# First FFN of an eight-core adaLN block: another order for the preparation of the tables, tile 1's filter, the last W1 products and the routers

## The edit

Mean and U norms of the preparation move from banks A, B to C, D. Between their products TensorE now does tile 1's latent product (`pe_lat`), its syndrome (`pe_syn`), weight (`pe_ws`) and the first half of its filter (`pe_conv(1, 0)`), all ahead of W2 group 1; the second half follows that group. The W1 pairs 12 to 15, which stood between the routers and the syndrome's steps, stand together after it. Tile 0's routers stand on either side of W2 group 2, and tile 1's transposes of `h2k`, its first router and tile 2's transposes come ahead of W2 group 3, which is split in two halves around the transposes of `zk`; tile 1's second router is last. VectorE and ScalarE are reordered to match; gamma's broadcast row lies in `h2k` instead of `tmp`, is loaded after tile 2's x, and the moments for tile 1's router have a place of their own.

```diff
-    gambc = tmp[:]
+    gambc = h2k.ap().bitcast(F32).rearrange("p a b -> p (a b)")
...
-    junk = qsb.ap().bitcast(BF16)
+    junk = hls.ap().bitcast(BF16)[:, 0, :]
...
         pool.dma_start(out=vg.ap().rearrange("p k d -> p (k d)"), in_=vh[:]).then_inc(S["v_d"], 16)
+        x_load(pool, 2)
+        pool.wait_ge(S["xn_c"], 3)
         pool.dma_start(out=gambc, in_=AP(gamh, 0, [[0, 128], [1, E]])).then_inc(S["gam_d"], 16)
-        x_load(pool, 2)
         for l in range(4, 16):
...
         pe_h1(pe, 1)
         for p in range(8, 12):
             pe_w1(pe, 0, p)
-        pe_prep(pe)
+        pe_lat(pe, 1)
+        pe_prep_router(pe)
+        pe_syn(pe, 1)
+        pe_prep_mean(pe)
+        pe_ws(pe, 1)
+        pe_prep_usq(pe, 0, 4)
+        pe_conv(pe, 1, 0)
+        pe_prep_usq(pe, 4, 8)
         pe_w2(pe, 0, 1)
+        pe_conv(pe, 1, 1)
+        for p in range(12, 16):
+            pe_w1(pe, 0, p)
         pe_route(pe, 0, 0)
-        pe_w1(pe, 0, 12)
+        pe_w2(pe, 0, 2)
         pe_route(pe, 0, 1)
-        pe_w1(pe, 0, 13)
-        pe_lat(pe, 1)
-        pe_w1(pe, 0, 14)
-        pe_syn(pe, 1)
-        pe_w1(pe, 0, 15)
-        pe_ws(pe, 1)
-        pe_conv(pe, 1, 0)
-        pe_w2(pe, 0, 2)
-        pe_conv(pe, 1, 1)
+        pe_h2(pe, 1)
+        pe_route(pe, 1, 0)
+        pe_h1(pe, 2)
+        pe_w2(pe, 0, 3, (0, 2))
         pe.wait_ge(S["z_c"], 2)
-        pe.wait_ge(S["gelu"], 16)
+        pe.wait_ge(S["h1_c"], 6)
         for g in range(2):
             for c in range(4):
                 mm = pe.transpose(tpb[2][:, 4 * g + c, :], zk[:, g, 128 * c:128 * (c + 1)], idb[:])
         mm.then_inc(S["zk_mm"], 1)
-        pe_h1(pe, 2)
-        pe_w2(pe, 0, 3)
-        pe_h2(pe, 1)
-        pe_route(pe, 1, 0)
+        pe_w2(pe, 0, 3, (2, 4))
         pe_route(pe, 1, 1)
         pe_dyn(pe, 0)
...
                 pe.wait_ge(S["h2t_c"], 2)
-            if t == 2 and g == 1:
-                pe.wait_ge(S["zt_c"], 1)
+            if t == 2:
+                pe.wait_ge(S["h2t_c"], 4)
...
-            pe.wait_ge(S["pq_c"], 2 * t + 2)
+            if t:
+                pe.wait_ge(S["gelu"], 16)
+            else:
+                pe.wait_ge(S["pq_c"], 2)
             pe.wait_ge(S["h2_c"], 2 * t + g + 1)
             for c in range(8):
-                mm = pe.transpose(tpb[g][:, c, :], h2k[:, g, 128 * c:128 * (c + 1)], idb[:])
+                mm = pe.transpose(tpb[2 * t + g][:, c, :], h2k[:, g, 128 * c:128 * (c + 1)], idb[:])
...
-    def pe_prep(pe):
+    def pe_prep_router(pe):
...
-        pe.wait_ge(S["h1_c"], 4)
+        pe.wait_ge(S["gelu"], 11)
         for c in range(8):
-            pe.matmul(bA, lnbc[:, c:c + 1].to_broadcast([128, 128]), wgc[:, c, :], start=(c == 0), stop=False)
-        pe.matmul(bA, onef[0:1, :], rbr, start=False, stop=True).then_inc(S["cnr_mm"], 1)
+            pe.matmul(bC, lnbc[:, c:c + 1].to_broadcast([128, 128]), wgc[:, c, :], start=(c == 0), stop=False)
+        pe.matmul(bC, onef[0:1, :], rbr, start=False, stop=True).then_inc(S["cnr_mm"], 1)
+
+    def pe_prep_mean(pe):
+        pe.wait_ge(S["gelu"], 12)
         for c in range(8):
             pe.wait_ge(S["wg_c"], c + 1)
-            mm = pe.matmul(bB, oneb[:], wgc[:, c, :], start=(c == 0), stop=(c == 7))
+            mm = pe.matmul(bD, oneb[:], wgc[:, c, :], start=(c == 0), stop=(c == 7))
         mm.then_inc(S["mean_mm"], 1)
+
+    def pe_prep_usq(pe, c0, c1):
         pe.wait_ge(S["cnr_c"], 1)
-        for c in range(8):
+        for c in range(c0, c1):
             pe.wait_ge(S["usq"], c + 1)
-            pe.matmul(bA, onef[:], rsb[:, c % 2, :], start=(c == 0), stop=(c == 7)).then_inc(S["usq_mm"], 1)
+            pe.matmul(bC, onef[:], rsb[:, c % 2, :], start=(c == 0), stop=(c == 7)).then_inc(S["usq_mm"], 1)
...
             elif n == 1:
-                pe.wait_ge(S["hl_c"], 2)
+                pe.wait_ge(S["h1_c"], 4)
...
             if g == 0:
                 pe.wait_ge(S["wgc_c"], 1)
                 pe.wait_ge(S["ut_c"], 1)
-                pe.wait_ge(S["mean_c"], 1)
+                pe.wait_ge(S["pq_c"], 4)
             else:
                 pe.wait_ge(S["clip_c"], 1)
                 pe.wait_ge(S["hl_c"], 1)
+        elif n == 1:
+            pe.wait_ge(S["h2t_c"], 4)
+            if g == 0:
+                pe.wait_ge(S["clip_c"], 2)
+                pe.wait_ge(S["hl_c"], 2)
+            else:
+                pe.wait_ge(S["h1_c"], 6)
+                pe.wait_ge(S["zt_c"], 1)
...
             pe.wait_ge(S["gelu"], 16 * t + p - 1)
+            if t == 0 and p == 12:
+                pe.wait_ge(S["un_v"], 1)
+            if t == 0 and p == 13:
+                pe.wait_ge(S["mean_c"], 1)
...
-    def pe_w2(pe, t, w):
+    def pe_w2(pe, t, w, part=(0, 4)):
...
-        for i in range(4):
+        for i in range(*part):
...
     def v_first(v):
         v_norm1(v, 1)
-        v_prep(v)
         v_uv(v, 1)
+        v_bits(v, 1)
+        v_prep_router(v)
+        v_syn(v, 1)
+        v_corr(v, 1)
+        v_prep_mean(v)
+        v_x2(v, 1, 0)
+        v_prep_unorm(v)
         v_norm1(v, 2)
+        v_prep_scale(v)
+        v_x2(v, 1, 1)
+        v_h2k(v, 1)
         v_clip(v, 0, 0)
         v_clip(v, 0, 1)
-        v_bits(v, 1)
-        v_syn(v, 1)
-        v_corr(v, 1)
+        v_h2stats(v, 1)
         v_top(v, 0)
         v.drain()
         v_z(v, 0)
-        v_x2(v, 1, 0)
-        v_x2(v, 1, 1)
-        v_h2(v, 1)
+        v.drain()
         v_clip(v, 1, 0)
         v_uv(v, 2)
         v_clip(v, 1, 1)
...
     def v_h2(v, n):
+        v_h2k(v, n)
+        if n == 0:
+            v_gate(v, 5, "row_gb", "gate_gb")
+        v_h2stats(v, n)
+
+    def v_h2stats(v, n):
+        v_moments(v, 2 + (n == 1), lambda g: h2k[:, g, :])
+
+    def v_h2k(v, n):
         v.drain()
...
-        if n == 0:
-            v_gate(v, 5, "row_gb", "gate_gb")
-        v_moments(v, 2, lambda g: h2k[:, g, :])
...
-        v.scalar_tensor_tensor(rsb[:, g, :], b0, rst[:, 2, g:g + 1], cnrb[:], ALU.mult, ALU.add)
+        v.scalar_tensor_tensor(rsb[:, g, :], b0, rst[:, 2 + (n == 1), g:g + 1], cnrb[:], ALU.mult, ALU.add)
...
-    def v_prep(v):
+    def v_prep_router(v):
         v.wait_ge(S["cnr_mm"], 1)
...
-        v.tensor_copy(cnrb[:], bA).then_inc(S["cnr_c"], 1)
+        v.tensor_copy(cnrb[:], bC).then_inc(S["cnr_c"], 1)
+
+    def v_prep_mean(v):
         v.wait_ge(S["mean_c"], 1)
         v.drain()
...
+
+    def v_prep_unorm(v):
         v.wait_ge(S["usq_mm"], 8)
-        v.tensor_scalar(rsb[:, 0, :], bA, 1e-12, None, ALU.max).then_inc(S["un_v"], 1)
+        v.tensor_scalar(rsb[:, 0, :], bC, 1e-12, None, ALU.max).then_inc(S["un_v"], 1)
+
+    def v_prep_scale(v):
         v.wait_ge(S["vsq"], 4)
...
-        a_prep(act)
+        a_prep_usq(act, 0, 2)
+        act.wait_ge(S["mean_mm"], 1)
+        act.activation(hls[:, 1, :], bD, AF.Copy, scale=1.0 / E).then_inc(S["mean_c"], 1)
+        a_prep_usq(act, 2, 6)
+        a_qcopy(act, 1, 0)
+        a_prep_usq(act, 6, 8)
+        a_prep_norms(act)
+        a_qcopy(act, 1, 1)
+        for p in range(12, 16):
+            a_gelu(act, 0, p)
         a_hlcopy(act, 0, 0)
-        a_gelu(act, 0, 12)
         a_hlcopy(act, 0, 1)
-        for p in range(13, 16):
-            a_gelu(act, 0, p)
+        a_h2(act, 1)
         a_route(act, 0)
-        a_qcopy(act, 1, 0)
-        a_qcopy(act, 1, 1)
+        a_hlcopy(act, 1, 0)
+        a_h1(act, 2)
         act.wait_ge(S["zk_mm"], 1)
         act.activation(zt.ap().rearrange("p c (g i) -> p g c i", g=2), tpb[2].rearrange("p (g c) i -> p g c i", g=2),
                        AF.Copy).then_inc(S["zt_c"], 1)
-        a_h1(act, 2)
-        a_h2(act, 1)
-        a_hlcopy(act, 1, 0)
         a_hlcopy(act, 1, 1)
         a_route(act, 1)
...
-            act.activation(h2t[:, t % 2, :, 128 * g:128 * (g + 1)], tpb[g], AF.Copy).then_inc(S["h2t_c"], 1)
+            act.activation(h2t[:, t % 2, :, 128 * g:128 * (g + 1)], tpb[2 * t + g], AF.Copy).then_inc(S["h2t_c"], 1)
...
-    def a_prep(act):
+    def a_prep_usq(act, c0, c1):
         act.wait_ge(S["ut_d"], 16)
-        act.wait_ge(S["pq_c"], 2)
-        for c in range(8):
+        for c in range(c0, c1):
             if c >= 2:
                 act.wait_ge(S["usq_mm"], c - 1)
             act.activation(rsb[:, c % 2, :], ut[:, c, :], AF.Square).then_inc(S["usq"], 1)
-        act.wait_ge(S["mean_mm"], 1)
-        act.activation(hls[:, 1, :], bB, AF.Copy, scale=1.0 / E).then_inc(S["mean_c"], 1)
```

More of the change, by code:

```diff
@@ L139, in build_nc @@
     st6 = A("st6", [128, 2, 2, 6], F32)
-    mv = A("mv", [128, 3, 2, 2], F32)
-    rst = A("rst", [128, 3, 2], F32)
+    mv = A("mv", [128, 4, 2, 2], F32)
+    rst = A("rst", [128, 4, 2], F32)
     nw = A("nw", [128, 3, 8], F32)
@@ L555, in pe_lat @@
             pe.wait_ge(S["clip_c"], 2 * n - 1)
-        elif n == 1:
-            pe.wait_ge(S["clip_c"], 2)
-        else:
+        elif n == 0:
             pe.wait_ge(S["ht_d"], 16)
@@ L602, in pe_route @@
                 pe.wait_ge(S["hl_c"], 1)
```

(8 more changed lines are left out.)

## What the kernel has to compute

```python
# one adaLN layer; x is 16 x 2048 x 1024, f32
mod = silu(c) @ wmod                                  # six rows of 1024 per sequence: sa ca ga sb cb gb
h = layernorm(x) * (1 + ca) + sa
x1 = ifft(fft(h) * filt).real                         # filt from one number of the data: a circular convolution
lat = x1 @ W_el + b_el;  bits = lat > 0
corrected = golay_correct(bits)                       # 12 syndromes, at most 3 bits flipped
x = x + ga * (x1 + corrected @ W_le + b_le)
h = layernorm(x) * (1 + cb) + sb
r = clip((layernorm(h) * ln_g + ln_b) @ router_W.T + router_b, -10, 10)
phi, idx = top_k(softplus(r), 8);  Z = phi / sum(phi) * tanh(sum(phi))
h_lat = h . unit_rows(raw_U)[idx]
dyn = (h_lat * Z) @ unit_rows(raw_V)[idx] * gamma
static = gelu(h @ W1.T) @ W2.T                        # 1024 -> 4096 -> 1024
x = x + gb * (static + dyn)
```

## The kernel as it stood

| | |
|---|---|
| time, median of three runs | 1375.54 us |
| time of the profiled execution | 1373.11 us |
| its span, slowest core (all cores) | 1372.0 us (1364.6 to 1372.0) |
| TensorE busy (share of span) | 1298.8 us (95%) |
| VectorE busy | 761.7 us (56%) |
| ScalarE busy | 313.6 us (23%) |
| chain that ended last | PE 84%, DVE 6%, DMA 5% |
| mean of one W1 matmul, one W2 matmul | 274 ns, 382 ns |

### Its profile

One profiled execution on the slowest core, in us unless ns is written; L12 is line 12 of the kernel. 1 busy time (PEld: TensorE's weight loads), 2 busy tenths in 40 slices (PEclk: granted clock), 3 DMA queues, 4 the chain that ended last, 5 costly groups with the idle time before them and its releaser, 6 DMA issues.

```text
span 1372.0 us, 21702 instructions; the slowest of 8 cores (1364.6 to 1372.0 us)
## 1 busy us (share of the span) xinstructions
PE 1298.8 (95%) x7789; PEld 745.6 (54%) x7789; DVE 761.7 (56%) x1747; ACT 313.6 (23%) x465; POOL 51.6 (4%) x100
## 2 busy tenths in 40 slices
PE   7998758899999999999979999999999999999997
PEld 1222524365656666666636565666666565656574
DVE  2527155766565757575636656574756666556421
ACT  1211242321312121313112131313121212222220
POOL 1011001000000000000000000000000000000000
PEclk9988999999999999999989999999999999999999
DMA  9899997557566564547584655646464656472534
GB/s 288 296 229 200 205 208 170 162 131 204 142 167 180 145 171 140 177 141 195 102 231 131 185 161 142 173 141 191 138 188 119 194 123 209 129 215 101 182 123 148
DMA packets 128955, 235.87 MB, mean 172 GB/s; under 512 B 80355, under 2 KB 80663, under 8 KB 124370
## 3 DMA queue, kind: packets, MB, share of 16 engines
q1 hardware_dynamic: 114416, 179.68, 45.1%
q0 software_dynamic: 13536, 54.21, 17.2%
q10 hardware_dynamic: 898, 0.59, 0.3%
HBM read 211.05 MB, written 25.24 MB: 172 GB/s over the span
## 4 chain that ended last, share of the span: by engine, by line
PE 84%; DVE 6%; DMA 5%; DVEq 1%; issue 1%; ACT 1%; SPq 0%; ACTq 0%; POOL 0%; POOLq 0%
PE ps L638 30%; PE ps L658 30%; PE ps L530 5%; PE ps L673 4%; PE ps L616 4%; PE ps L619 4%; DMA vg<-V 3%; PE ps L590 2%; PE ps L587 2%; DMA w2r<-w2bf_scr 2%; PE ps L562 1%; DVE st L745 1%; DVE h2k L825 1%; DVE tmp L823 1%; PE ps L588 1%
## 5 line engine op out<-in xcount | busy, mean ns | idle before, releaser
L658 PE MATMUL ps<-w2r,hid 128*128 128x512 bf16 x2048 | 459.5, 382 | 35.6 <-DMA w2r<-W2T 22.8
L638 PE MATMUL ps<-h2t,w1t 128*128 128x256 bf16 x4096 | 463.7, 274 | 1.3 <-ACT h2t L1103 1.3
L638 PEld LDWEIGHTS ps<-h2t,w1t 128*128 128x128 bf16 x4096 | 397.2, 98 | 62.7 <-issue 8.6
L658 PEld LDWEIGHTS ps<-w2r,hid 128*128 128x128 bf16 x2048 | 199.4, 98 | 280.8 <-issue 53.0
L1221 ACT ACTIVATE hid<-ps 128x512 bf16<-128x512 f32 x256 | 152.8, 597 | 411.1 <-PE ps L638 411.0
L798 DVE TENSOR_TENSOR tmp<-ps,qsb 128x512 f32<-128x512 f32 x32 | 22.1, 691 | 169.4 <-ACT qsb L1197 169.3
L772 DVE TENSOR_SCALAR h1t<-h1t,sacol 128x256 bf16<-128x256 bf16 x128 | 34.2, 340 | 125.7 <-DMA h1t<-xnb 123.5
L745 DVE BATCH_NORM_STATS2 st<-xs 128x6 f32<-128x512 f32 x128 | 79.1, 681 | 13.4 <-DMA xs<-x 9.2
L874 DVE TENSOR_TENSOR tmp<-ps,bcg 128x512 f32<-128x512 f32 x64 | 41.2, 686 | 55.8 <-PE ps L673 53.0
L1203 ACT ACTIVATE hls<-ps 128x512 f32<-128x512 f32 x32 | 19.1, 597 | 223.6 <-PE ps L619 223.6
L616 PE MATMUL ps<-wgc,h2t 128*128 128x512 bf16 x256 | 61.5, 384 | 4.0 <-DVE rsb L837 2.4
(11 more groups left out here) (207 smaller groups left out, 887.8 us busy)
## 6 DMA issues: line engine op xcount, KB each, us to landing
w2r<-w2bf_scr SPq DMA_DIRECT2D x240, 512.0 KB, 4.7
xs<-x POOLq DMA_DIRECT2D x32, 512.0 KB, 6.7
out<-xs POOLq DMA_DIRECT2D x32, 512.0 KB, 2.9
w2r<-wmod SPq DMA_DIRECT2D x12, 1024.0 KB, 8.3
xs<-wmod SPq DMA_DIRECT2D x12, 1024.0 KB, 9.6
w1t<-W1T POOLq DMA_DIRECT2D x8, 1024.0 KB, 46.2
w2r<-W2T POOLq DMA_DIRECT2D x16, 512.0 KB, 17.7
w2bf_scr<-w2r SPq DMA_DIRECT2D x16, 512.0 KB, 8.7
```

The source lines that it names most:

```text
L638: mm = pe.matmul(psap[:, 2 + p % 2, T * j:T * (j + 1)], w1t[:, grp, c, o:o + 128], h2t[:, t % 2, c, :], start=(c == 0), stop=(c == 7))
L658: mm = pe.matmul(bout[g][h], hid[:, w % 2, 2 * i + j, 128 * g:128 * (g + 1)], w2r[:, k % 4, j, 512 * h:512 * (h + 1)], start=(w == 0 and i ...
```

## Timing with the edit

Run time went down by 1.0%.

The changed kernel is faster: the ratio of its time to the kernel before is 0.9897, 95% interval [0.9859, 0.9934], so 14 us of 1375.07 us (9 to 19 us). Its undisturbed runs took 1358.36, 1359.14 and 1365.22 us; a fourth, in which one die ran at a lower clock, is left out of the ratio. The spans of the profiled cores went from 1364.6 to 1372.0 us before to 1348.1 to 1357.2 us.

The account below looks back on a forecast made before the run. It took W2 group 1 as bound by transfers and later tiles by TensorE; 4.4 us of moved products, 4.8 of closed gaps and 1 of clock sum to 10.2 us, giving 1365.5 us, range 1360.5 to 1371.0.

Parts of the forecast that it names:

- group 1 is bound by its transfers and ends where it did: W2 group 1, first FFN: bound by transfers the reorder leaves alone, so it should end near 208 us as before.
- 4.4 us of products leave the stretch: Tile 1's latent product and first filter half move into the idle 8 us, out of the critical stretch: 4.4 us.
- about 6 of 10.8 us of idle time would stay: TensorE from W2 group 1's end to tile 1's first W1 product: about 10.8 us idle, some 6 stay.
- 3.5 us of it ahead of zk's transposes: zk transposes wait for h1 copies, on ScalarE behind a copy that waits for VectorE's z: 3.5 us idle stays.
- The copies of h2k: Copies of tile 1's transposed h2k, in the critical stretch: about 1.5 us of idle time stays.
- late W2 parts: W2 parts arriving late in the critical stretch: 1 us of idle time stays.
- the lower clock would give back 1 us: TensorE between W2 group 1 and tile 1: less time at the low clock gives about 1 us more.
- 4.8 of gaps: Idle time of TensorE in the critical stretch that goes away, with some 6 of about 10.8 us staying: 4.8 us.
- the later tiles pass the gain on: From tile 1 on: bound by TensorE, which hardly waits, so the 10.2 us gain reaches the end.
- The way to a slower time that was named: VectorE's longer chain ahead of the routers comes late, TensorE waits some 12 us more: 1378 us; chance of slower 0.04.

## Looking back

### Why the prediction was right, and what it missed

The main cause of the measured gain: the first half of tile 1's filter went into the time in which TensorE waits for the transfers of W2 group 1, and this let VectorE begin its chain (filter sums, moments, h2k, clip) early: its first row starts at 185.76 us, 21 us ahead of the end of group 1, where before it started at 236.03 us, 28 us behind it. (With the filter put back and all else new it starts at 221.48 us, 11 us behind it.) Alone the move shortened the stretch from group 1 to tile 1 by 5.8 us (63.5 to 57.7). On top of it the new order of routers and W2 groups shortened it by another 7.2 us (to 50.5). The new order without the move gave nothing: 64.4 us, and a time of 0.9993 of the kernel before, [0.9956, 1.0029]. A delay of 12.92 us on VectorE alone, with TensorE's work and order untouched, lengthened the stretch by 16.7 us and took all of the gain (1.0029, [1.0011, 1.0047]), while 4.48 us of products added to TensorE cost 3.8 us.

Point by point:

- That group 1 is bound by its transfers and ends where it did: right. TensorE's wait at its start went from 8.60 to 4.98 us, and the group's end from 208.2 to 207.2 us in the profiled cores.
- That 4.4 us of products leave the stretch: right. With the move alone the stretch shrank by 5.8 us; the products are 4.4 us of it.
- That about 6 of 10.8 us of idle time would stay, 3.5 us of it ahead of zk's transposes: right on the cores that kept their clock in tile 1's first router. On cores 1, 3 and 4 the stretch has 6.1 to 6.3 us of idle time, and zk's transposes wait 3.54 us. On the profiled core and four others tile 1's first router ran in part at 1.2 GHz; its 16 matmuls of 128x512 took 1.7 us longer, the wait for zk was 1.85 us, shorter by the same 1.7 us, and 4.3 us of idle time stayed there. The copies of h2k cost 1.99 us (1.5 expected), late W2 parts 0.26 us (1 expected).
- That the lower clock would give back 1 us: too small, and this is the term that was mis-sized. Before, on the profiled core, 16 matmuls of group 3 took 5.30 us instead of 3.62 and tile 1's first router 2.94 + 2.57 us instead of 1.89 + 1.89, some 3.4 us in all. On core 1 of the changed kernel none of this is left: the granted clock is 1.00 over the whole stretch of 50.54 us. On the profiled core the 1.7 us of the router are left, but they only fill a wait, and its stretch is 50.39 us. On cores 3 and 4 group 3 lost 1.7 us behind the wait, and the stretch is 52.2 us.
- The sum of 10.2 us (4.4 of products, 4.8 of gaps, 1 of clock) was thus 2.8 us short of the 13.0 us measured in the profiled cores. The predicted 1365.5 us lies above the three measured times, by 0.3 to 7.1 us; two of them (1358.36 and 1359.14) lie below the range, whose lower end is 1360.5, and the ratio puts the time at 0.9897 x 1375.07 = 1360.9 us, just inside it.
- That the later tiles pass the gain on: right, 1100.4 against 1099.6 us from tile 1's start to the end. That TensorE hardly waits there is not quite so: at 696.80 us it stood 10.21 us for W2's bf16 copies, in the changed kernel 9.64 us at 682.23 us, so this wait passed the gain on as well.
- That gaps and moved products add up as terms of their own: wrong as a picture, though the sum came near. In these runs the gaps closed only where VectorE's chain was early, so the two terms depend on each other: 5.8 us for one, a loss of 0.9 us for the other, 13.0 us for both.
- The way to a slower time that was named, VectorE's chain coming some 12 us late before the routers, at 1378 us: it is real. With 12.92 us of delay the kernel took 1.0029 x 1375.07 = 1379.1 us. In the changed kernel TensorE waits for the clip on six of the eight cores, by 0.18 to 0.77 us, so the chain has no slack; on the other two it waits 0.4 us for group 2's last part of W2, so a still earlier chain would gain little. The prediction gave no arrival time for it; that it comes just in time was luck.

The rows of the last 16 matmuls of group 3 and of tile 1's first router before (profiled core 6):

```profile
248.70 5.30 PE L658 MATMUL ps<-w2r,hid 128*128 128x512 bf16 x16 [2.00 <-DMA w2r<-W2T]
...
258.46 2.94 PE L616 MATMUL ps<-wgc,h2t 128*128 128x512 bf16 x8 [1.58 <-ACT h2t L1103]
```

Tile 1's first router and the wait ahead of zk's transposes on two cores of the changed kernel, core 1 first, then the profiled core 7:

```profile
231.38 1.89 PE L628 MATMUL ps<-wgc,h2t 128*128 128x512 bf16 x8 [1.99 <-ACT h2t L1140]
...
242.88 0.61 PE L423 MATMUL ps<-idb,zk 128*128 128x128 bf16 x8 [3.54 <-ACT h1t L1135]
```

```profile
234.20 2.80 PE L628 MATMUL ps<-wgc,h2t 128*128 128x512 bf16 x8 [1.99 <-ACT h2t L1140]
...
245.69 0.61 PE L423 MATMUL ps<-idb,zk 128*128 128x128 bf16 x8 [1.85 <-ACT h1t L1135]
```

From the router's start to the transposes 11.50 and 11.49 us pass: in that part VectorE's and ScalarE's steps for z and the copies of h1 set the time, at either clock of TensorE.

Why the late part of the order pays is seen when it alone is put back: group 3 of W2 then stands directly behind tile 0's second router and tile 2's transposes, its parts have not landed, TensorE waits 3.02 us, runs 16 matmuls in 5.50 us instead of 3.62 us, and the stretch is 6.0 us longer. The parts of group 3 can be loaded only as group 2 gives up its buffers; tile 1's router between the two groups covers that time.

The chain of waits of the kernel before already ran through VectorE in this stretch (start us, us, what):

```profile
213.09 1.29 DVEq L836
214.38 0.66 DVE rsb L835
215.80 1.89 PE ps L616 x8
...
236.03 0.69 DVE tmp L798
...
250.66 1.28 DVE tmp L823
252.03 1.29 DVE h2k L825
```

The clip, the filter's sums and h2k stand on it, with TensorE and ScalarE in between. The prediction read TensorE's waits one by one and did not follow this chain. The Trainium skill, in "Perfetto Trace Analysis", section "Optimization Strategy", says to find what blocks the busy engine and then to make those dependencies start sooner or complete faster; the first is what this change did, and the runs agree with 13.0 us. Two things are not settled. One is the remaining 1 us between the 13.0 us of the stretch and the 14 us of the ratio, whose interval is wider than that. The other is VectorE's own order: with the filter put back, tile 0's clip still stood behind tile 1's h2k. Whether the new order of routers and W2 groups would pay without the move if that clip came first, as it did before, no run shows.

### What to carry to other kernels

When a stretch waits for transfers, move into it not just any work of the right size but the head of the chain that releases the work behind it: here the same 4.4 us of products were worth 5.8 us by themselves and 13.9 us once the order behind them relied on their early end. A better order on the busy engine is worth only what the engines that feed it can follow; before counting its closed gaps, walk the releasing chain in the other engine's program order and see whether it arrives in time. Between two groups that share a ring of buffers, put work that is already released, so that the second group's loads land under it.

### What was not expected of the hardware

A wait on TensorE can cost more than its length. With 12.92 us of delay on VectorE the stretch grew by 16.7 us, 14.6 us of it idle time and 1.7 us busy time of the same matmuls (medians of the cores; 46.10 to 49.95 us of busy time between the profiled cores). In the profiled core, after an idle time of 12.58 us, which ended at 246.59 us, the granted clock was 0.67 of 2.4 GHz in the window from 242 to 258 us, a mean of stretches at 2.4 and at 1.2 GHz, and eight matmuls of 128x512 took 3.57 us instead of 1.89 us. Not every wait has this price: in the changed kernel three cores waited 3.54 us ahead of zk's transposes, and the 16 matmuls of group 3 behind them took 5.30 us on two (cores 3 and 4) and 3.62 us on one (core 1). The Trainium skill, in "TensorE: Matmul & The Clock Gate", section "Wait — 56ns, not 53.3ns?", gives 426.7 and 215.7 ns from start to start for matmuls of 512 columns at the two clocks; 3.57 / 8 = 0.45 us and 1.89 / 8 = 0.24 us, which include the last one's full length, agree with that.
